# A four-block graph network on one core: in the last block's first pass the destination gathers trail the source gathers by eight chunks, and ScalarE sums its squares itself

### Which function is being tuned?

```python
def _layernorm(x, axis=-1, eps=1e-05):
    m = jnp.mean(x, axis=axis, keepdims=True)
    v = jnp.var(x, axis=axis, keepdims=True)
    return (x - m) / jnp.sqrt(v + eps)

def _graph_conv(h, norm, src, dst, W, b, activation):
    h = h * norm[:, None]
    h = h @ W
    msgs = jnp.take(h, src, axis=0)
    agg = jax.ops.segment_sum(msgs, dst, num_segments=N_NODES)
    h = agg * norm[:, None] + b
    return jax.nn.relu(h) if activation else h

x = _layernorm(x + _L0_gnn_ref(x, edge_index, edge_attr_32, ...))
x = _layernorm(x + _L1_gnn_ref(x, ..., src, dst))
x = _layernorm(x + _L2_gnn_ref(edge_index, x))      # segment_sum(x[src], dst)
x = _layernorm(x + _L3_gnn_ref(x, node_vec, src, dst, W0, b0, W1, b1, W2, b2))  # three _graph_conv
```

### What was edited?

The buffer for both ends is split into one for sources and one for destinations, three deep each. The first pass runs over 57 rounds: round c gathers, adds and scales the sources of chunk c and the destinations of chunk c - 8, and the rounds past the 49th have destinations only. The statistics of a round cover both. The squares with one operation over 128x512 and a reduction on VectorE become eight operations over 128x64, each of which writes its sum as well. The last scan and the last two rectifications come first in their rounds. The buffer of sums is zeroed ahead of the first pass.

```diff
+    DLAG = 8
+    DB = 3
-        ee = sb("both_ends", [P, EB, 2 * CT, 2 * H])
+        ee = sb("src_rows", [P, EB, CT, 2 * H])
+        ed = sb("dst_rows", [P, DB, CT, 2 * H])
...
+        ends = lambda c: 0 <= c < CHUNKS + DLAG
...
-            for c in range(CHUNKS):
-                b = c % EB
-                if c >= EB:
-                    pool.wait_ge(ze_r, c - EB + 1)
-                for t in range(CT):
-                    col = slice(c * CT + t, c * CT + t + 1)
-                    pool.indirect_dma_start(ee[:, b, t, :], None, g["XA2"],
-                                            bass.IndirectOffsetOnAxis(g["src_down"][:, col], 0)).then_inc(got_e[b], 16)
-                    pool.indirect_dma_start(ee[:, b, CT + t, :], None, g["XA2"],
-                                            bass.IndirectOffsetOnAxis(g["dst_down"][:, col], 0)).then_inc(got_e[b], 16)
+            for c in range(CHUNKS + DLAG):
+                if chunk(c):
+                    if c >= EB:
+                        pool.wait_ge(ze_r, c - EB + 1)
+                    for t in range(CT):
+                        col = slice(c * CT + t, c * CT + t + 1)
+                        pool.indirect_dma_start(ee[:, c % EB, t, :], None, g["XA2"],
+                                                bass.IndirectOffsetOnAxis(g["src_down"][:, col], 0)).then_inc(got_e[c % EB], 16)
+                d = c - DLAG
+                if chunk(d):
+                    if d >= DB:
+                        pool.wait_ge(ze_r, c - DB + 1)
+                    for t in range(CT):
+                        col = slice(d * CT + t, d * CT + t + 1)
+                        pool.indirect_dma_start(ed[:, d % DB, t, :], None, g["XA2"],
+                                                bass.IndirectOffsetOnAxis(g["dst_down"][:, col], 0)).then_inc(got_x[d % DB], 16)
...
-                act.activation(esq[:, :, :], ze[:, c % 2, :, :], ACT.Square).then_inc(esq_r, 1)
+                for t in range(2 * CT):
+                    last = act.activation(esq[:, t, :], ze[:, c % 2, t, :], ACT.Square, accum_out=ste[:, 0, t:t + 1])
+                last.then_inc(esq_r, 1)
...
-            for n in range(-1, CHUNKS + 2):
-                if chunk(n):
+            for n in range(-1, CHUNKS + DLAG):
+                if chunk(n - 2) and n >= CHUNKS:
+                    rectify(0, n - 2)
+                if ends(n):
                     root_e.root(act, n + 1)
-                if chunk(n + 1):
+                if ends(n + 1):
                     square_e(n + 1)
-                if chunk(n - 2):
+                if chunk(n - 2) and n < CHUNKS:
                     rectify(0, n - 2)
...
+                b, d = c % EB, c - DLAG
+                if chunk(c - 2):
+                    dve.wait_ge(x3s_r, c - 1)
+                elif c >= 2:
+                    dve.wait_ge(x3d_r, c - 1 - DLAG)
+                if chunk(c):
+                    dve.wait_ge(got_e[b], 64 * (c // EB + 1))
+                    dve.tensor_tensor(zs[:, c % 2, :, :], ee[:, b, :, 0:H], ee[:, b, :, H:2 * H], ALU.add).then_inc(zs_r, 1)
+                if chunk(d):
+                    dve.wait_ge(got_x[d % DB], 64 * (d // DB + 1))
+                    last = dve.tensor_tensor(ze[:, c % 2, CT:2 * CT, :], ed[:, d % DB, :, 0:H], ed[:, d % DB, :, H:2 * H], ALU.add)
+                if chunk(c):
+                    dve.wait_ge(zs_r, c + 1)
+                    dve.wait_ge(xb_in[c % 3], 16 * (c // 3 + 1))
+                    last = dve.tensor_tensor(ze[:, c % 2, 0:CT, :], zs[:, c % 2, :, :], xb[:, c % 3, :, :], ALU.add)
+                last.then_inc(ze_r, 1)
...
-            for n in range(-1, CHUNKS + 1):
-                if chunk(n):
+            for n in range(-1, CHUNKS + DLAG):
+                if n == CHUNKS:
+                    scan(0, n - 1)
+                if ends(n):
                     dve.wait_ge(esq_r, n + 1)
-                    root_e.link(dve, dve.tensor_reduce(ste[:, 0, :], esq[:, :, :], AX.X, ALU.add))
                     root_e.variance(dve)
-                if chunk(n - 1):
+                if 0 < n < CHUNKS:
                     scan(0, n - 1)
-                if chunk(n + 1):
+                if ends(n + 1):
                     add_e(n + 1)
```

More of the change, by code:

```diff
@@ L1987, in tail @@
         pB = pC[:, 2, :]
-        got_e = [sem(f"ends_gathered{n}") for n in range(EB)]
+        got_e = [sem(f"src_gathered{n}") for n in range(EB)]
+        got_x = [sem(f"dst_gathered{n}") for n in range(DB)]
         got_h = [[sem(f"h{k}_gathered{n}") for n in range(HB)] for k in range(2)]
@@ L2239, in _ @@
             dve.memset(st[:, :, :], 0.0)
+            setup(dve.memset(ze[:, :, :, :], 0.0))
             both = g["both_down"]
@@ L2308, in scale_h @@
                 dve.tensor_tensor(hn[:, c % 2, :, :], hs[:, c % HB, :, :], over_tiles(pN[:, c * CT:(c + 1) * CT], H, CT), ALU.mult).then_inc(hn_r, 1)
-            for n in range(-1, CHUNKS + 1):
-                if chunk(n):
+            for n in range(-1, CHUNKS + DLAG):
+                if n == CHUNKS:
+                    scan(0, n - 1)
+                if ends(n):
                     dve.wait_ge(esq_r, n + 1)
-                    root_e.link(dve, dve.tensor_reduce(ste[:, 0, :], esq[:, :, :], AX.X, ALU.add))
                     root_e.variance(dve)
-                if chunk(n - 1):
+                if 0 < n < CHUNKS:
                     scan(0, n - 1)
-                if chunk(n + 1):
+                if ends(n + 1):
                     add_e(n + 1)
-                if chunk(n):
-                    cols = slice(n * CT, (n + 1) * CT)
+                if ends(n):
                     root_e.inverse(dve, n + 1)
[L2322 to L2327, removed]
+                    d = n - DLAG
+                    cols, down = slice(n * CT, (n + 1) * CT), slice(d * CT, (d + 1) * CT)
+                    if chunk(n):
+                        dve.tensor_tensor(rn[:, :], re[:, 0:CT], both[:, cols], ALU.mult).then_inc(rn_r, 1)
+                    if chunk(d):
+                        dve.tensor_tensor(x3d[:, down, :], ze[:, n % 2, CT:2 * CT, :], over_tiles(re[:, CT:2 * CT], H, CT), ALU.mult).then_inc(x3d_r, 1)
+                    if chunk(n):
+                        dve.wait_ge(rn_r, n + 1)
+                        if n >= 2:
+                            dve.wait_ge(turned, n - 1)
+                        dve.tensor_tensor(x3s[:, n % 2, :, :], ze[:, n % 2, 0:CT, :], over_tiles(rn[:, :], H, CT), ALU.mult).then_inc(x3s_r, 1)
                 for m in dense_calls(0, n):
```

### Where does the old version spend its time?

The page is one execution under the profiler, slowest core; times in us unless marked ns, Lnnn a source line. Parts: engine busy times, 40 slices in busy tenths (PEclk is TensorE's granted clock), DMA queues, the critical chain, the costliest instruction groups (busy, mean ns, idle before and its releaser), DMA issues. The chain is left out here.

```text
span 3923.8 us, 43184 instructions
## 1 busy us (share of the span) xinstructions
PE 2534.2 (65%) x12369; PEld 1796.5 (46%) x12369; DVE 2714.2 (69%) x5779; ACT 1497.0 (38%) x2672; POOL 2542.6 (65%) x2554
## 2 busy tenths in 40 slices
PE   6888888868887849999958888842222245433232
PEld 3555555544444435555537777732222234322221
DVE  6777655568887457887856877758999968633333
ACT  4555555545555525555534444422222212100000
POOL 4444444445777746666637777767777577677776
PEclk9999988886565567777769999975555555555555
DMA  4545444441222222232214444446677557411111
GB/s 125 171 166 173 166 166 145 163 170 55 62 65 69 57 55 73 79 78 73 74 37 145 146 134 128 140 152 210 221 238 238 196 182 232 126 37 38 37 38 29
DMA packets 256064, 479.08 MB, mean 122 GB/s; under 512 B 94546, under 2 KB 142004, under 8 KB 242902
## 3 DMA queue, kind: packets, MB, share of 16 engines
q1 hardware_dynamic: 173190, 375.37, 27.9%
q0 software_dynamic: 81536, 100.77, 10.7%
q10 hardware_dynamic: 1104, 0.20, 0.0%
HBM read 274.20 MB, written 204.95 MB: 122 GB/s over the span
## 5 line engine op out<-in xcount | busy, mean ns | idle before, releaser
L2110 POOL DMA_INDIRECT h_rows<-H,src_row x392 | 378.0, 964 | 175.1 <-issue 110.0
L866 POOL DMA_INDIRECT ends<-in_norm_x,dst_edge x196 | 193.5, 987 | 361.6 <-DMA messages<-ends 315.8
L2154 PE MATMUL pT<-ident,h_scaled 128*64 128x128 f32 x392 | 104.0, 421 | 430.5 <-DVE h_scaled L2308 430.5
L2154 PE MATMUL pT<-ident,x_src 128*64 128x128 f32 x196 | 52.0, 421 | 398.3 <-DVE x_src L2327 398.3
L2168 PE MATMUL pW<-w_biased,running 65*128 65x64 f32 x1176 | 278.1, 418 | 48.0 <-DVE running L2300 44.9
L1370 POOL DMA_INDIRECT XA<-x_rows,scat_down_x x196 | 195.6, 998 | 172.3 <-DVE x_rows L1648 122.5
L2168 PEld LDWEIGHTS pW<-w_biased,running 65*128 65x128 f32 x1176 | 265.2, 330 | 84.4 <-DVE running L2300 81.7
L2308 DVE TENSOR_TENSOR h_scaled<-h_rows,pR 128x256 f32<-128x256 f32 x98 | 40.4, 412 | 356.2 <-DMA h_rows<-H,src_row 356.2
L2154 PEld LDWEIGHTS pT<-ident,h_scaled 128*64 128x64 f32 x392 | 57.3, 169 | 452.0 <-DVE h_scaled L2308 444.7
L1362 POOL DMA_INDIRECT src_own_rows<-T,src_slot x196 | 202.5, 1033 | 90.6 <-issue 58.2
L892 POOL DMA_INDIRECT T<-x_rows,scat_dst x196 | 198.3, 1012 | 85.6 <-issue 58.0
(11 more groups left out here) (390 smaller groups left out, 7972.7 us busy)
## 6 DMA issues: line engine op xcount, KB each, us to landing
XA<-fill_tile SPq DMA_DIRECT2D x50, 1024.0 KB
x_and_sum<-XA SPq DMA_DIRECT2D x50, 1024.0 KB, 4.8
T<-y SPq DMA_DIRECT2D x50, 528.0 KB
x_tile<-T SPq DMA_DIRECT2D x50, 528.0 KB
x_turned<-in_x_turned SPq DMA_DIRECT2D x50, 512.0 KB
X2B<-y SPq DMA_DIRECT2D x50, 512.0 KB, 2.9
x_dense<-X2B SPq DMA_DIRECT2D x50, 512.0 KB, 6.2
out<-y SPq DMA_DIRECT2D x50, 512.0 KB, 4.9
```

Of the source, the lines that this page charges most:

```text
L866: pool.indirect_dma_start(ends[:, b, t, ND:XS], None, g["in"]["norm_x"], bass.IndirectOffsetOnAxis(g["dst_edge"][:, col], 0)).then_inc(got ...
L2110: pool.indirect_dma_start(hs[:, b, t, :], None, H12[k], bass.IndirectOffsetOnAxis(g["src_row"][:, col], 0)).then_inc(got_h[k][b], 16)
L2154: last = pe.transpose(pT[m % 2][0:H, t * P:(t + 1) * P], src[:, c % 2, t, :], g["ident"][:, :])
```

### What were the times without the change?

| what | value |
|---|---|
| median of 3 runs | 3918.85 us |
| the profiled execution | 3926.22 us, span 3923.8 us |
| PE busy | 2534.2 us (65%) |
| DVE (VectorE) busy | 2714.2 us (69%) |
| ACT (ScalarE) busy | 1497.0 us (38%) |
| POOL (GpSimd) busy | 2542.6 us (65%) |
| gathers of sources in the first pass (L2094) | 196, 194.3 us busy |
| gathers of destinations in the first pass (L2096) | 196, 186.1 us busy |
| gathers from H, second and third pass (L2110) | 392, 378.0 us busy |

### What happened to the run time?

Run time stayed within half a per cent, down by 0.39%.

The changed kernel took 3908.18 us (median of 20 runs, 3892.55 to 3938.61), the kernel before 3924.46 us (20 runs, 3908.91 to 3937.01). The ratio is 0.9961, 95% interval 0.9945 to 0.9977: 15.3 us less, between 9.0 and 21.6. The forecast of 28 us is a ratio of 0.9929, outside that interval.

A forecast was written before the change was run, and what follows sets the result against it. GpSimd was taken to bound the last block's first pass, VectorE close behind. Filling the 40.9 us wait with 40 us of gathers, against waits of about 9 and 4 us, gave 28 us less: 3891 us, range 3876 to 3909.

The forecast's parts named there:

- The forecast of 28 us: First pass of the last block: pass two starts near 3118 in place of 3146, 28 us less.
- A gather takes 1.25 us, wherever it is put.: GpSimd, first pass: gathers repeat every 1.25 us; the last 32 destination gathers, 40 us, move into the wait for H.
- The squares are about neutral, as VectorE waits for ScalarE what it saved.: Each chunk: VectorE loses a 0.68 us reduction; without a dense call it waits 1 to 2 us for ScalarE's eight squares.
- 9 us of waits in the first eight chunks, some 4 us at the end.: GpSimd waits about 9 us while sources run alone; eight short rounds behind the trailing gathers may hold it 4 us more.
- The sum of 13: GpSimd's forecast waits: about 9 us in the first eight chunks and some 4 us behind the trailing gathers.
- 8.5 us for a chunk of sources alone: First eight chunks: VectorE needs some 8.5 us a chunk, GpSimd 5 us, so GpSimd waits with three buffers.
- H is complete before the trailing gathers end.: End of the first pass: H complete by some 3108 us, trailing gathers ending near 3114.
- the source chain: Work completing H at the first pass's end: from about 3075 for 29 us, plus a few for the tail's order.

### Why the forecast had the side right and the size too large

Measured were 15.3 us less (9.0 to 21.6), forecast were 28. The main cause of the gain is as forecast: GpSimd stood still for 40.9 us between the last gather of the first pass and the first one from H, because VectorE, TensorE, ScalarE and the store still had to finish the last source rows. With the last 32 destination gathers put there the wait is 0.3 us. With the lag cut to four chunks 10.0 us of it came back, and the pass took 523.3 us in place of 518.5 (one profile each; the timed runs, ratios 0.9964 and 0.9961, don't tell the two apart).

**A gather takes 1.25 us, wherever it is put.** This is the step that failed: the forecast moved gathers and left out of its sum that they can grow. The 392 gathers averaged 0.9975 us in place of 0.9704 (without the 0.30 us of issue), 10.6 us in all. The trace of before had shown that the time of a gather is not fixed: its source gathers averaged 0.99 us, where a single one took 0.94. A gather that meets no add with two operands in SBUF lasts 0.945 us in both kernels. One that starts while such an add runs is held, and ends 0.82 us after the add. So a 0.41 us add made a gather up to 0.28 us longer, and the 1.22 us dense add up to 1.04 (a gather of 1.98 us). The change did not bring more such adds to a chunk but moved them against the gathers: the 37 that start in the add that completes the source rows went from 0.98 to 1.08 us, 32 in place of 4 had the add of the source halves begin near their end (1.08 us), and the 34 that start in the dense add took 1.24 us, where 31 had taken 1.19. With one of the two operands of the first of these adds kept in PSUM, its 37 gathers were back at 0.944 us and the pass took 515.3 us. The gathers grew with the squares alone too (to 1.012 us) and hardly with the lag alone (0.979). The Trainium skill's page "SBUF — State Buffer", section "Who interferes with whom", says that a VectorE instruction with two SBUF inputs contends with a GpSimd instruction that reads SBUF; the trace agrees, by the 0.944 against 1.084 us. The same page's section "SBUF: two separate sides" has the one that starts first keep the shared ports for its whole instruction, with the other fully blocked. Here that is so only in part: an add that begins inside a running gather keeps its 0.39 to 0.41 us, and the gather is held only at its start or near its end.

**The squares are about neutral, as VectorE waits for ScalarE what it saved.** This step failed too. With the lag alone the pass took 531.6 us and the kernel 3921.07 (ratio 0.9987, 0.9964 to 1.0009); with both, 518.5. The reductions taken off VectorE were 49 x 0.68 = 33 us, and it waited 14.4 us for the squares; it was busy 366.6 of 400 us, where it is 384.6 with the lag alone. The lag needs that: eight more rounds at the end and sources that run ahead are VectorE work, and without the squares GpSimd waited 28.4 us for it, with them 7.9. Alone the squares make the pass 7.5 us longer (548.1), by the longer gathers. So the halves are worth -9.0 and +7.5 us, and -22.1 together.

**9 us of waits in the first eight chunks, some 4 us at the end.** The sum of 13 was too high and in the wrong place. GpSimd waited for nothing in the first eight chunks, 1.3 us soon after them, and 6.6 us in two waits near the end of the pass for a free destination buffer. The forecast had VectorE need 8.5 us for a chunk of sources alone; its first six adds that complete such a chunk started 6.1 us apart (2611.9 to 2642.4). The waits at the end are lost time: with six destination buffers in place of three they went, and the pass took 511.2 us. The kernel then took 3902.32 us (4 runs, ratio 0.9934, 0.9909 to 0.9958), an interval that overlaps that of three buffers.

**H is complete before the trailing gathers end.** Right: the first gather from H follows the last trailing one after 0.30 us, with six buffers too. The working was partly lucky. The forecast gave the source chain 29 us and a few more from the last source gather on; it took 35.5 us to the issue of the last store (3067.0 to 3102.5), and 38.5 before (3105.5 to 3144.0). The 29 us run from VectorE's add of the last chunk, 12 us behind the gather. The sources ended 4 us sooner in the pass than forecast and the trailing gathers ran until 3120.1, so that the miss cost nothing. The last six stores of the rectified rows in this pass, in the kernel after and in that before (shortest, median and longest ns of issue, start of the first and the last):

```profile
L2061 SPq DMA_DIRECT2D H<-h_out x6: 319/320/432, 3061.1 to 3102.5; - x6
L2056 SPq DMA_DIRECT2D H<-h_out x6: 319/320/432, 3101.9 to 3144.0; - x6
```

Taken together the forecast pass was 540.6 - 28 = 512.6 us. 10.6 us for longer gathers and 5.1 us less of waits make 518.1; the trace has 518.5. What stays open is the rest, 22.1 us in the pass of the one profile against 15.3 (9.0 to 21.6) in 20 timed runs. The code ahead of the pass began it anywhere within 28 us over nine profiles, and the code behind it, hardly touched by any of the edits, took 772.5 to 778.1 us. The pass was profiled once for each kernel, so how far its own length varies was not measured.

### What carries over to other kernels?

Where a phase ends in a wait for the last of one kind of data, look for work of the bottleneck engine that only a later phase needs, and trail it by as much as the wait is long. The trailing work still takes rounds on the engines behind it: free them first, and give it enough buffers, or the wait moves there (28.4 us here without the lighter VectorE, 7.9 with it, 1.3 with six buffers). When GpSimd's gathers are the bottleneck, an add of VectorE with both operands in SBUF is not free off the critical path. Look at the spread of one gather's durations before pricing a change by its shortest, and try one operand in PSUM; here that took 3.2 us off the pass in one profile.

### What did the runs show of the hardware?

- An indirect gather of 128 rows lasts 0.94 us by itself. If it starts while VectorE runs an add with two operands in SBUF, it ends 0.82 us after the add (or after its 0.94 us, if that is later), up to 1.98 us in all.
- An add of 128x256 keeps its time, 0.39 to 0.43 us, in 338 such meetings of the nine profiles. In 17 others the gather started within 0.04 us of the add's start: there the gather took 0.94 us and the add 0.46 to 0.49.
- 836 gathers that start during a 128x1024 operation of VectorE with one operand in SBUF and one in PSUM took 0.94 to 0.96 us, and so did 559 that start during a reduction that reads SBUF alone.
- Which gathers are hit depends on where VectorE's adds fall in them. In the kernel after the add of the source halves began 0.75 to 0.79 us into 30 gathers, and 20 of these took 1.16 to 1.18 us, the other ten 0.94. That VectorE's waiting for gathered rows (29 times with the squares alone, 10 before) sets this place is likely but was not tested by itself.
- Operations of 0.17 to 0.20 us with two SBUF operands cost little: with one of the two operands in PSUM the pass took 518.0 us in place of 518.5, and 544.7 in place of 548.1 with the squares alone.
- A ScalarE square of 128x64 with its sum is two records, 0.24 and 0.19 us, one pair each 0.24 us; eight take about 2.0 us where one square of 128x512 takes 0.63.
